# Two expert stages of a four-layer kernel: five weight slots and earlier dispatch in layer 2, woven norms and moved splits in layer 3

## The chip, the cores and the metric

The kernel runs on one core of a Trainium2 chip. Its time is device microseconds for one execution, the median of several runs; shorter is better. The profile is of one execution of the same program.

## What is computed

Four layers work on a residual stream x of 4 x 256 tokens with 128 features. Each layer is a cross attention and then a feed-forward part with 8 experts, and each part adds its result to x. The change touches the feed-forward parts of the second and third layers (called layers 2 and 3 in what follows, as a reader counts them; the reference calls them L1 and L2), and the weights of layer 3's attention.

```python
def _L1_ffn_ref(x, Wr, br, W1, b1, W2, b2):          # layer 2
    expert_idx = jnp.argmax(xf @ Wr.T + br, axis=-1)  # one expert a token
    h = jax.nn.relu(jnp.einsum('td,efd->etf', xf, W1) + b1[:, None, :])
    y = jnp.einsum('etf,edf->etd', h, W2) + b2[:, None, :]
    out = y[expert_idx, jnp.arange(xf.shape[0])]

def _L2_ffn_ref(...):                                 # layer 3
    nx = _ln(x, ln_g, ln_b)
    w = top 2 of softmax(nx @ router_w), rescaled
    h1 = _gelu(einsum('th,ehf->etf', nx, up_W) + up_b)
    s0 = _gelu(_ln(h1[0, 4] @ spec0_W + spec0_b, ln0_g, ln0_b))
    t1 = _gelu(h1[1, 5] @ spec1a_W + spec1a_b)
    s1 = _ln(t1 @ spec1b_W + spec1b_b, ln1_g, ln1_b)
    s2 = _gelu(h1[2, 6] @ spec2_W + spec2_b)
    h2 = h1 with s0, s1, s2 at experts 0, 4 / 1, 5 / 2, 6
    y = einsum('eth,te->th', h2 @ down_W + down_b, w) + x
```

## The kernel before

Every engine has its own program, written out by hand in order (pe_program, act_program, dve_program, pool_program, sp_program); semaphores with fixed counts tie them together. An instruction that waits holds up all that stand behind it on its engine. The 1024 tokens are eight tiles of 128, two halves of four tiles. PE is the matmul engine TensorE, DVE VectorE, ACT ScalarE, POOL GpSimd; SP only issues transfers.

**Layer 2's experts (RoutedExperts, stage f1).** Tokens are sorted by expert, half by half, into 11 blocks of 128 rows of one expert each. The router's logits go to PSUM bank 7 (Router.pe, L625), Router.dve makes the one-hot choice (L653 to L952), pe_ranks counts with small matmuls (L960 to L964), and dve_dispatch (L974 to L1004) makes each token's row and each block's expert. GpSimd scatters the tokens' rows to DRAM (L1014), SP loads them sorted (sp_rows, L1021), and SP loads each block's weights of its expert, up, down and bias in one transfer (sp_weights, L1034; SP reads the expert's number and waits, from the fifth block on, for the down product of the block that had the slot). pe_step runs, for block n, an up product (L1072) and then the down product (L1085) of block n - 2; ACT applies ReLU between them (L1123); DVE copies the result out (dve_step, L1132). Results are stored (L1042) and gathered back (L1050) and added to x. Row transposes (L1060) come in groups of four, four and three blocks. The first half's router and dispatch stand inside the attention before it (pe_attention12 and dve_attention12, last batch, heads 0 and 1). The second half's norm, router, ranks, and both halves' bias products stand between the blocks, at fixed block numbers (L2149 on in pe_program).

The weights of layer 3's attention (wa2, 2 MB) are one transfer, issued when layer 2's attention has ended, since wa1 lies in the same buffer. That buffer's 20 x 128 first columns hold wa1; wa2 has 32 x 128.

**Layer 3's experts (FeedForward2, stage f2).** Two groups of four experts; the tokens' two halves are separate jobs. A job is a letter, an expert and a half: U up product, Z product with the first special weights into rows (bias added by DVE, then layer norm over 512 features), R transposes of the normalised rows, A and S other special products, D down product. PE and ACT go through the list `order`. All products but R and D are made of three passes of a high and a low part (split_product, L770), 12 matmuls of 512 columns for a bank in U; the parts of weights are made by GpSimd, a cast and a subtraction (pool_expert, L1777 and L1779; pool_spec, L1788 and L1790), those of activations by DVE (dve_lows, L1934 and L1937). For Z, DVE adds the bias out of banks 6 and 7 (L1947; the third tile needs the first one's bank), takes statistics (L1950, L1953), GpSimd takes the power (pool_rstd, L1799 and L1801), and DVE normalises (dve_norm, L1962), four tiles a half. R (L1870) waits for its half's four normalisations, D is L1885. dve_first (L1915, L1919) adds the first layer norm of x to x. Before, DVE takes all rows and statistics of the first half, then those of the second, then normalises both. SP loads the special weights of a group (sp_spec, L1764) in four pieces named 0, 1a, 1b and 2 of 2048, 1024, 1024 and 2048 columns, and an expert's up and down weights (L1770) in two slots; the second group's come when the first group's last user of the buffer is done. GpSimd's order is one line of instructions, so each split stands in a queue with pool_rstd:

```python
for i in range(FeedForward2.GROUPS):
    f2.pool_expert(pool, 4 * i + 1)
    f2.pool_rstd(pool, i, 0)
    f2.pool_spec(pool, i, "1a")
    f2.pool_spec(pool, i, "1b")
    f2.pool_expert(pool, 4 * i + 2)
    f2.pool_rstd(pool, i, 1)
    f2.pool_spec(pool, i, "2")
    f2.pool_expert(pool, 4 * i + 3)
    if i == 0:
        f2.pool_spec(pool, 1, "0")
        f2.pool_expert(pool, 4)
```

**Layer 4's experts (GatedExperts)** are sorted in the same way, with five slots of 768 KB and down products one step late; the change leaves them.

## Time and profile before

| | us |
|---|---|
| median of 3 runs (lowest, highest) | 1216.61 (1210.08, 1220.96) |
| the profiled execution | 1220.82 |
| its span, first to last instruction | 1219.0 |
| PE busy | 982.2 (81%) |
| DVE busy | 717.2 (59%) |
| ACT busy | 465.2 (38%) |
| POOL busy | 222.4 (18%) |
| mean granted clock of TensorE | 0.891 |

Times in the views are microseconds from the span's start. Layer 2's experts lie between about 461 and 546, layer 3's attention behind them, layer 3's experts between about 785 and 1088. "Idle before" an instruction is put down to what ended last of what it waited for; "issue" is a wait that ended with nothing that the profile shows, such as a transfer. The granted clock is a share of TensorE's full clock of 2.4 GHz.

### The profile page before, as it was taken

How to read it: one execution, taken by the hardware profiler on the slowest of the kernel's cores; microseconds unless marked ns; L12 is line 12 of the kernel's file. 1: busy time of each engine (PE TensorE's matmuls, PEld its weight loads, DVE VectorE, ACT ScalarE, POOL GpSimd, SP SyncE). 2: the span in 40 equal slices, each digit the busy share in tenths (PEclk: the TensorE clock that was granted, in tenths of full speed). 3: DMA queues.
4: the chain of work that ended last, by engine and by line, in shares of the span. 5: the costliest groups of instructions: out<-in, count | busy, mean ns of one | idle time of the engine just before them, and what ended most of it. 6: DMA issues, size and time to landing. Idle time of an engine off the chain costs nothing.

```text
span 1219.0 us, 16890 instructions
## 1 busy us (share of the span) xinstructions
PE 982.2 (81%) x5734; PEld 746.8 (61%) x5734; DVE 717.2 (59%) x3080; ACT 465.2 (38%) x1131; POOL 222.4 (18%) x223
## 2 busy tenths in 40 slices
PE   4342742999999987688999798788989987996998
PEld 2131531899956556664655364567779776974797
DVE  4999999322266652037675866667551677346434
ACT  2223313443356553336565456523222233222331
POOL 3243324123200011101000300102140133010121
PEclk9565665899999988899999898988989989996899
DMA  7000000022100025633000000000111000000593
GB/s 268 1 1 1 1 1 1 18 87 76 46 1 1 1 79 199 183 112 147 2 1 1 1 1 1 1 1 1 52 52 52 18 18 0 18 26 1 205 326 127
DMA packets 29621, 64.87 MB, mean 53 GB/s; under 512 B 2648, under 2 KB 18784, under 8 KB 28512
## 3 DMA queue, kind: packets, MB, share of 16 engines
q1 hardware_dynamic: 27488, 59.56, 14.4%
q10 hardware_dynamic: 1024, 2.14, 0.5%
q0 software_dynamic: 1024, 2.10, 0.5%
q8 instruction: 46, 0.75, 0.3%
q14 instruction: 39, 0.32, 0.1%
HBM read 58.02 MB, written 5.77 MB: 52 GB/s over the span
## 4 chain that ended last, share of the span: by engine, by line
PE 54%; DVE 14%; ACT 6%; issue 4%; DMA 2%; POOL 2%; POOLq 0%; ACTq 0%; SPq 0%; DVEq 0%
PE ps L770 15%; PE ps L1885 5%; PE ps L830 5%; ACT a_probs L1464 5%; PE ps L1423 3%; DVE a_probs L1531 3%; DVE f_z L1962 2%; PE ps L1378 2%; PE ps L1393 2%; PE ps L1085 2%; PE ps L1341 2%; PE ps L1072 2%; PE ps L1437 2%; PE ps L1358 2%; PE ps L1244 2%
## 5 line engine op out<-in xcount | busy, mean ns | idle before, releaser
L1464 ACT ACTIVATE a_probs<-ps,a_negmax 128x320 f32<-128x320 f32 x192 | 98.7, 526 | 92.3 <-DVE a_negmax L1514 92.3
L1514 DVE TENSOR_REDUCE a_negmax<-ps 128x1 f32<-128x320 f32 x192 | 80.7, 482 | 19.4 <-PE ps L1393 18.3
L1423 PE MATMUL ps<-a_probsT,a_v 128*64 128x256 f32 (+1 forms) x576 | 81.8, 402 | 4.6 <-ACT a_oT L1480 4.6
L1409 PE MATMUL ps<-consts_sb,a_probs 128*128 128x128 f32 x384 | 71.4, 288 | 11.6 <-DVE a_probs L1531 6.1
L1393 PE MATMUL ps<-a_k,a_q 64*128 64x320 f32 x384 | 72.1, 485 | 10.2 <-ACT a_probs L1464 9.8
L559 DVE MATCH_REPLACE8 a_w<-a_top,a_w 128x64 f32<-128x64 f32 x384 | 74.9, 209 | 0.0
L1897 ACT ACTIVATE f_h<-ps,vecs_sb 128x512 f32<-128x512 f32 x64 | 44.1, 689 | 73.7 <-PE ps L770 73.4
L1531 DVE TENSOR_SCALAR a_probs<-a_probs,a_sums 128x320 f32<-128x320 f32 x192 | 68.6, 421 | 1.7
L480 PE MATMUL ps<-consts_sb,a_prob 128*128 128x128 f32 x64 | 14.8, 409 | 67.0 <-POOL a_prob L606 40.7
L1409 PEld LDWEIGHTS ps<-consts_sb,a_probs 128*128 128x128 f32 x384 | 48.0, 147 | 33.8 <-ACT a_probsT L1472 20.7
L1976 DVE SCALAR_TENSOR_TENSOR x_res<-ps,r_comb,x_res 128x128 f32<-128x128 f32 x64 | 18.0, 345 | 81.0 <-PE ps L1885 80.9
L853 DVE SCALAR_TENSOR_TENSOR x_res<-ps,r_comb,x_res 128x128 f32<-128x128 f32 x64 | 18.0, 345 | 73.5 <-PE ps L830 69.3
L1472 ACT ACTIVATE a_probsT<-ps 128x512 f32<-128x512 f32 x96 | 52.5, 610 | 21.3 <-PE ps L1410 21.3
L830 PEld LDWEIGHTS ps<-wf_sb,f_h 128*128 128x128 f32 x512 | 59.6, 192 | 1.3
L1885 PEld LDWEIGHTS ps<-wf_sb,f_h 128*128 128x128 f32 x512 | 60.1, 197 | 0.3
L1885 PE MATMUL ps<-wf_sb,f_h 128*128 128x128 f32 x512 | 60.1, 279 | 0.0
L1423 PEld LDWEIGHTS ps<-a_probsT,a_v 128*64 128x64 f32 (+1 forms) x576 | 34.0, 137 | 42.3 <-issue 36.1
L830 PE MATMUL ps<-wf_sb,f_h 128*128 128x128 f32 x512 | 59.8, 275 | 0.0
L1393 PEld LDWEIGHTS ps<-a_k,a_q 64*128 64x128 f32 x384 | 32.4, 193 | 44.7 <-ACT a_probs L1464 26.9
L840 ACT ACTIVATE f_h<-ps 128x512 f32<-128x512 f32 x64 | 37.7, 598 | 53.2 <-PE ps L770 49.2
L184 POOL TENSOR_SCALAR r<-mv 128x4 f32<-128x4 f32 x16 | 3.2, 201 | 296.1 <-DVE mv L175 295.8
L480 PEld LDWEIGHTS ps<-consts_sb,a_prob 128*128 128x128 f32 x64 | 11.8, 213 | 70.2 <-POOL a_prob L606 42.0
(283 smaller groups left out, 2418.6 us busy)
## 6 DMA issues: line engine op xcount, KB each, us to landing
wf_sb<-wf_dram SPq DMA_DIRECT2D x24, 512.0 KB, 3.4
ws_sb<-wf_dram SPq DMA_DIRECT2D x16, 768.0 KB, 4.8
ws_sb<-wf_dram SPq DMA_DIRECT2D x22, 514.0 KB, 3.8
ws_sb<-ws_dram SPq DMA_DIRECT2D x4, 1024.0 KB, 5.7
wa_sb<-wf_dram SPq DMA_DIRECT2D x5, 768.0 KB, 4.7
wa_sb<-wa_dram SPq DMA_DIRECT2D x1, 2048.0 KB, 8.2
routed_y<-wf_sb SPq DMA_DIRECT2D x8, 256.0 KB, 4.3
ws_sb<-ws_dram SPq DMA_DIRECT2D x4, 512.0 KB, 6.1
```

Source lines behind the costliest of these rows:

```text
L559: v.match_replace(k.w[:, tt, h, :], top[:, h, :], src[:, tt, h, :], imm_value=NEG).then_inc(s_top, 1)
L770: mm = nc.tensor.matmul(out, w, x, start=(n == 0), stop=(n == len(passes) - 1))
L830: mm = k.nc.tensor.matmul(k.ps[:, 4 + u % 2, t * P:(t + 1) * P], k.h[:, u % 2, f, t * P:(t + 1) * P], w[:, F + f * P:F + (f + 1) * P], sta ...
L1393: k.nc.tensor.matmul(k.ps[:, m, 0:self.KEYS], k.aq[64 * hh:64 * hh + 64, j, qt * P:(qt + 1) * P], k.ak[64 * hh:64 * hh + 64, j, :], start= ...
L1409: k.nc.tensor.transpose(k.ps[:, 4 + hh, c * S + qt * P:c * S + (qt + 1) * P], prob[:, c * P:(c + 1) * P], const(k, "ident"))
L1423: mm = k.nc.tensor.matmul(k.ps[64 * hh:64 * hh + 64, 7, 0:S], k.av[0:r, c, h * 64:(h + 1) * 64], k.apt[0:r, j % 2, hh, c, :], start=(c == ...
L1464: k.nc.scalar.activation(k.ap[:, slot, :], k.ps[:, m, 0:self.KEYS], ACT.Exp, bias=k.anm[:, slot:slot + 1], scale=1.0, accum_out=k.asm[:, s ...
L1472: k.nc.scalar.activation(k.apt[:, j % 2, hh, 0:2, :], k.ps[:, 4 + hh, :].rearrange("p (c q) -> p c q", c=2), ACT.Copy).then_inc(self.s_ta, 1)
L1514: v.tensor_reduce(k.anm[:, slot:slot + 1], k.ps[:, m, 0:self.KEYS], AX, ALU.max, negate=True).then_inc(self.s_mx, 1)
L1531: v.tensor_scalar(k.ap[:, slot, :], k.ap[:, slot, :], k.asm[:, slot:slot + 1], None, ALU.mult).then_inc(self.s_pn, 1)
L1885: mm = k.nc.tensor.matmul(k.ps[:, 4 + d % 2, tt * P:(tt + 1) * P], h[:, half, f, tt * P:(tt + 1) * P], k.wf[:, e % 2, F + f * P:F + (f + 1 ...
L1897: m = a(k.h[:, half, f, :], src, ACT.Gelu, bias=v("up_b", 4 * FC, e * FC + f), scale=1.0)
```

## The change

In layer 2: five slots of 1028 columns in place of four of 1536; the first half's router and dispatch one step earlier in the last batch of the attention; the second half's norm, router and dispatch earlier among the blocks, the bias products later; SP loads the second half's rows before that half's weights. wa2 is laid out as out, values, keys, queries, and loaded in five parts: columns 2560 to 4096 behind layer 1's loads, three parts of 512 columns at blocks 5, 7 and 9 of the second half, and the first 1024 columns behind them; the first product waits for four parts, the out product for the last (PARTS, s_wo2). In layer 3: the first group starts with U00, Z00, U01; DVE weaves rows, statistics and normalisations of both halves; statistics have their own place for each half; GpSimd's splits get other places, and one waits for the second half's norm (hatted). Kept out below: the new arguments that pass one half or single tiles, the offsets q_at, k_at and v_at, and the bank and place of the first layer norm.

```diff
@@ slots, weights of layer 3's attention
-    SLOTS = {1: 4, 3: 5}
+    SLOTS = {1: 5, 3: 5}
+    PARTS = {1: 1, 2: 4}
-                pe.wait_ge(k.s_wa[self.layer], 16)
+                pe.wait_ge(k.s_wa[self.layer], 16 * self.PARTS[self.layer])
+        if b == 0 and self.layer == 2:
+            pe.wait_ge(k.s_wo2, 16)
-    k.wexp = [k.ws2[:, j * 3 * F:(j + 1) * 3 * F] for j in range(4)]
+    w1 = 2 * F + FC
+    k.wexp = [k.ws2[:, j * w1:(j + 1) * w1] for j in range(5)]
@@ FeedForward2
-        head = ["U00", "U01", "Z00", "Z01", "U10", "U11", "R00", "R01", "D00", "D01", "A10", "A11", "Z10", "Z11",
-                "U20", "U21", "R10", "R11", "D10", "D11"]
+        heads = (["U00", "Z00", "U01", "U10", "Z01", "U11"], ["U00", "U01", "Z00", "Z01", "U10", "U11"])
+        middle = ["R00", "R01", "D00", "D01", "A10", "A11", "Z10", "Z11", "U20", "U21", "R10", "R11", "D10", "D11"]
...
+    def dve_first_rows(self, dve, i, e):
+        for tt in range(4):
+            self.dve_row(dve, i, e, 0, tt)
+            self.dve_stat(dve, i, e, 0, tt)
+        self.dve_moments(dve, i, e, 0)
+
+    def dve_second_rows(self, dve, i, e):
+        for tt in range(4):
+            self.dve_row(dve, i, e, 1, tt)
+            if tt:
+                self.dve_norm(dve, i, e, 0, (tt - 1,))
+        self.dve_norm(dve, i, e, 0, (3,))
+        for tt in range(4):
+            self.dve_stat(dve, i, e, 1, tt)
+        self.dve_moments(dve, i, e, 1)
@@ pe_program
         f1.pe_step(pe, n)
-        if n == 1:
+        if n == 0:
+            norm.pe(pe, N_F1 + 1, TR)
+        elif n == 1:
+            rt.pe(pe, 1, 1, N_F1 + 1, 7)
+        elif n == 3:
+            f1.pe_ranks(pe, 1, 7)
+        elif n == 5:
+            f1.read(pe, 1)
             f1.bias2.pe_transposes(pe, 0, 7)
-        elif n == 2:
-            norm.pe(pe, N_F1 + 1, TR)
+        elif n == 6:
             f1.bias2.pe_product(pe, 0, 7)
-        elif n == 4:
+        elif n == 8:
             f1.bias2.added(pe, 0)
-            rt.pe(pe, 1, 1, N_F1 + 1, 7)
-        elif n == 6:
-            f1.pe_ranks(pe, 1, 7)
-        elif n == f1.BLOCKS + 1:
-            f1.read(pe, 1)
             f1.bias2.pe_transposes(pe, 1, 7)
-        elif n == f1.BLOCKS + 3:
+        elif n == 9:
             f1.bias2.pe_product(pe, 1, 7)
...
+            if (i, job) == (0, ("Z", 0, 0)):
+                f2.bias2.pe_transposes(pe, 0, 4)
+                f2.pe_rows(pe, i, job, (0, 1))
+                norm.pe(pe, N_F2 + 1, 5)
+                f2.pe_rows(pe, i, job, (2,))
+                rt.pe(pe, 2, 1, N_F2 + 1, 5)
+                f2.bias2.pe_product(pe, 0, 4)
+                f2.pe_rows(pe, i, job, (3,))
+                continue
             f2.pe(pe, i, job)
@@ pe_attention12
+            if j == 0 and b == B - 1:
+                a.oT_read(pe, b - 1, a.NP - 1)
+                rt.pe(pe, layer, 0, following, PVB)
             if j + 1 < a.NP:
                 a.pe_scores(pe, b, j + 1)
...
             if j == 1 and b == B - 1:
                 rt.read(pe, layer, 0)
+                if routed:
+                    k.setup.tables_ready(pe)
+                    routed.pe_ranks(pe, 0, PVB)
+                    routed.read(pe, 0)
@@ dve_program
+    rt.dve(dve, 1, 1, 7)
+    f1.dve_onehot(dve, 1)
     for n in range(2 * f1.BLOCKS):
...
         if n == 1:
+            f1.dve_dispatch(dve, 1, 7)
+        elif n == 4:
             f1.bias2.dve(dve, 0, 7)
-        elif n == 2:
-            rt.dve(dve, 1, 1, 7)
-            f1.dve_onehot(dve, 1)
-        elif n == 4:
-            f1.dve_dispatch(dve, 1, 7)
-        elif n == f1.BLOCKS + 2:
+        elif n == 7:
             f1.bias2.dve(dve, 1, 7)
...
     norm.dve_xh(dve, N_F2 + 1)
+    dve.wait_ge(k.s_rows, 16)
+    f2.dve_row(dve, 0, 0, 0, 0)
     f2.dve_first(dve, 0)
+    f2.dve_row(dve, 0, 0, 0, 1)
     split.dve(dve, 3, N_F2 + 1)
+    f2.dve_row(dve, 0, 0, 0, 2)
+    rt.dve(dve, 2, 1, 5)
+    f2.dve_row(dve, 0, 0, 0, 3)
     f2.dve_lows(dve, 0, "U", 0, 1)
+    for tt in range(4):
+        f2.dve_stat(dve, 0, 0, 0, tt)
+    f2.dve_moments(dve, 0, 0, 0)
     f2.dve_first(dve, 1)
...
+            f2.dve_first_rows(dve, i, 0)
-        f2.dve_stats(dve, i, 0, 0)
...
-        f2.dve_stats(dve, i, 0, 1)
-        f2.dve_norm(dve, i, 0, 0)
+        f2.dve_second_rows(dve, i, 0)
...
@@ dve_attention12
+            if (b, j) == (3, 0) and routed:
+                rt.dve(dve, layer, 0, PVB)
+                routed.dve_onehot(dve, 0)
             a.dve_probsT(dve, b, j)
             if j + 1 < a.NP:
                 a.dve_normal(dve, b, j + 1)
...
+            elif (b, j) == (3, 0) and routed:
+                routed.dve_dispatch(dve, 0, PVB)
...
-            elif (b, j) == (3, 1) and routed:
-                routed.dve_dispatch(dve, 0, PVB)
@@ pool_program
+    f2.pool_expert(pool, 1)
     norm.pool(pool, N_F2 + 1)
-    for i in range(FeedForward2.GROUPS):
...
+    norm.hatted(pool, N_F2 + 1)
+    for name in ("1a", "1b", "2"):
+        f2.pool_spec(pool, 0, name)
+    f2.pool_rstd(pool, 0, 0, 0)
+    f2.pool_rstd(pool, 0, 0, 1)
+    f2.pool_expert(pool, 2)
+    f2.pool_spec(pool, 1, "0")
+    f2.pool_rstd(pool, 0, 1, 0)
+    f2.pool_rstd(pool, 0, 1, 1)
+    f2.pool_expert(pool, 3)
+    f2.pool_spec(pool, 1, "1a")
+    f2.pool_spec(pool, 1, "1b")
+    f2.pool_expert(pool, 4)
+    f2.pool_spec(pool, 1, "2")
+    f2.pool_expert(pool, 5)
...
@@ sp_program
+    k.setup.sp_wa2(sp, W1, W2)
     n = f1.BLOCKS
     for c in range(f1.SLOTS):
         f1.sp_weights(sp, 0, c)
     f1.sp_rows(sp, 0)
-    a1.ready(sp, T - 1)
-    sp.dma_start(k.wa2[:, :], k.d["wa2"]).then_inc(k.s_wa[2], 16)
     for c in range(f1.SLOTS, n):
         f1.sp_weights(sp, 0, c)
         if c == 8:
             f1.sp_store(sp, 0, 0)
+    f1.sp_rows(sp, 1)
+    a1.ready(sp, T - 1)
     for c in range(n):
         f1.sp_weights(sp, 1, c)
         if c == 0:
             f1.sp_store(sp, 0, 1)
-            f1.sp_rows(sp, 1)
         elif c == 3:
             f1.sp_store(sp, 0, 2)
+        elif c in (5, 7, 9):
+            a = 2 * F + (c - 5) // 2 * F
+            k.setup.sp_wa2(sp, a, a + F)
         elif c == 8:
             f1.sp_store(sp, 1, 0)
+    sp.dma_start(k.wa2[:, 0:2 * F], k.d["wa2"][:, 0:2 * F]).then_inc(k.s_wo2, 16)
```

## Rows read from the trace of the kernel before

**Rows 1.** TensorE's waits, 430 to 550 us: waited for, us in total, times, longest

```profile
PE ps L1072 <- issue: 12.0, 12, 3.0
PE ps L1060 <- DMA wf_sb<-routed_x: 9.0, 2, 5.2
```

**Rows 2.** TensorE's waits, 780 to 1090 us

```profile
PE ps L1870 <- DVE f_z L1962: 20.6, 4, 5.7
PE ps L770 <- DVE f_z L1947: 5.4, 5, 2.2
PE ps L209 <- DVE xhat L200: 5.3, 1, 5.3
```

**Rows 3.** The chain of work, 425 to 550 us: start, us, what

```profile
456.52 4.69 DMA wf_sb<-routed_x
...
477.47 0.99 PE ps L1072 x8
478.46 0.89 PE ps L1085 x8
...
492.39 7.01 DMA wf_sb<-routed_x
...
519.03 2.98 issue
```

**Rows 4.** The chain of work, 775 to 950 us

```profile
803.97 11.21 PE ps L770 x48
...
830.94 2.39 DVE stat L1950 x4
...
834.33 1.25 POOL r L1801
...
835.60 7.39 DVE f_z L1962 x4
```

**Rows 5.** VectorE's line L1962, 833 to 845 us: count, durations min/median/max in ns

```profile
L1962 DVE TENSOR_SCALAR f_z<-f_z,mv,r x8: 514/863/2614, 833.6 to 840.4; 128x512 f32<-128x512 f32 x8
```

**Rows 6.** Busy us by stretch: PE, PEld, DVE, ACT, POOL, granted clock, DMA share, GB/s

```profile
822.80:827.10 4.30, 4.25 (x12) 3.34 (x13) 0.59 (x1) 0.00 (x0) 0.00 (x0) 0.60 0.00 0
793.50:804.00 10.50, 10.45 (x37) 7.96 (x37) 5.40 (x13) 5.17 (x8) 0.00 (x0) 0.55 0.00 1
```

**Rows 7.** VectorE's timeline, router and dispatch of the first half, layer 2

```profile
436.22 0.19 DVE L653 TENSOR_TENSOR r_lg<-ps,rows_sb 128x32 f32<-128x32 f32 x1
...
438.08 0.18 DVE L952 CAST d_onehot<-r_comb 128x32 bf16<-128x32 f32 x1
...
442.77 0.20 DVE L974 COPY d_rank<-ps 128x40 f32<-128x40 f32 x1 [0.36 <-PE ps L964]
...
445.42 0.16 DVE L1004 CAST d_owner<-d_owner_f 1x11 uint32<-1x11 f32 x1
```

**Rows 8.** Transfers by issue: count, KB each, median us to landing

```profile
ws_sb<-wf_dram SPq DMA_DIRECT2D x22, 514.0 KB, 3.8
```

**Rows 9.** TensorE's waits, 1145 to 1206 us (layer 4's sorted experts), all of them

```profile
PE ps L1244 <- ACT f_h L1114: 1.4, 2, 0.7
```

**Rows 10.** Busy us by stretch, layer 4's sorted experts

```profile
1166.00:1168.00 2.00, 2.00 (x20) 2.00 (x19) 0.30 (x2) 0.98 (x2) 0.00 (x0) 1.00 1.09 433
```

**Rows 11.** GpSimd's timeline, first and last of four split instructions

```profile
835.47 1.04 POOL L1788 CAST f_ws_high<-ws_sb 128x1024 fp32r<-128x1024 f32 x1
...
840.30 2.40 POOL L1790 TENSOR_TENSOR ws_sb_r<-ws_sb,f_ws_high 128x1024 fp32r<-128x1024 f32 x1
```

**Rows 12.** VectorE's lines, 785 to 1046 us: count, busy us, mean ns, idle before

```profile
L1947 DVE TENSOR_TENSOR f_z<-ps,rows_sb 128x512 f32<-128x512 f32 x32 | 21.5, 686 | 31.0 <-PE ps L770 31.0
```

**Rows 13.** TensorE's timeline, transposes of one half

```profile
837.33 1.91 PE L1870 MATMUL ps<-consts_sb,f_z 128*128 128x128 f32 x16
```

**Rows 14.** GpSimd's lines, 785 to 1046 us: count, busy us, mean ns, idle before

```profile
L1790 POOL TENSOR_TENSOR ws_sb_r<-ws_sb,f_ws_high 128x2048 fp32r<-128x2048 f32 x3 | 13.7, 4569 | 0.2
L1779 POOL TENSOR_TENSOR wf_sb_r<-wf_sb,f_w_high_r 128x512 fp32r<-128x512 f32 x6 | 8.1, 1346 | 0.5
```

More of the change, by code:

```diff
@@ L1301, in __init__ @@
         self.w, self.cT = (k.wa1, k.c1T) if layer == 1 else (k.wa2, k.c2T)
-        self.wo_at = 3 * self.W if layer == 2 else 4 * self.W
+        self.q_at, self.k_at, self.v_at, self.wo_at = (self.W * i for i in ((0, 1, 2, 4) if layer == 1 else (3, 2, 1, 0)))
         self.s_in, self.s_q, self.s_qe, self.s_k, self.s_ke = s("inputs"), s("q"), s("q_out"), s("k"), s("k_out")
@@ L1340, in pe_k @@
         if j < self.NP:
-            mm = t.matmul(k.ps[:, bank, 0:self.KEYS], self.w[:, W + j * P:W + (j + 1) * P], k.at[:, :], start=True, stop=True)
+            mm = t.matmul(k.ps[:, bank, 0:self.KEYS], self.w[:, self.k_at + j * P:self.k_at + (j + 1) * P], k.at[:, :], start=True, stop=True)
         else:
@@ L1378, in pe_v @@
             k.nc.tensor.matmul(k.ps[0:r, 4 + n % 2, :], k.at[:, c * P:c * P + r],
-                               self.w[:, 2 * self.W + g * 512:2 * self.W + (g + 1) * 512], start=True, stop=True).then_inc(self.s_v, 1)
+                               self.w[:, self.v_at + g * 512:self.v_at + (g + 1) * 512], start=True, stop=True).then_inc(self.s_v, 1)
     def pe_scores(self, pe, b, j):
@@ L1729, in __init__ @@
         self.s_hi, self.s_lo, self.s_first = s("h_high"), s("h_low"), s("first_steps")
-        head = ["U00", "U01", "Z00", "Z01", "U10", "U11", "R00", "R01", "D00", "D01", "A10", "A11", "Z10", "Z11",
-                "U20", "U21", "R10", "R11", "D10", "D11"]
+        heads = (["U00", "Z00", "U01", "U10", "Z01", "U11"], ["U00", "U01", "Z00", "Z01", "U10", "U11"])
+        middle = ["R00", "R01", "D00", "D01", "A10", "A11", "Z10", "Z11", "U20", "U21", "R10", "R11", "D10", "D11"]
         tails = (["S20", "S21", "U30", "D20", "U31", "D21", "D30", "D31"],
                  ["S20", "U30", "D20", "D30", "S21", "U31", "D21", "D31"])
-        self.order = [[(o[0], int(o[1]), int(o[2])) for o in head + tails[i]] for i in range(self.GROUPS)]
+        self.order = [[(o[0], int(o[1]), int(o[2])) for o in heads[i] + middle + tails[i]] for i in range(self.GROUPS)]
         self.index, self.before_bank, last, n = {}, {}, {}, 0
@@ L1845, in pe_special, with pe_rows @@
                 .then_inc(self.s_up, 1)
-    def pe_rows(self, pe, i, job):
+    def pe_rows(self, pe, i, job, tiles=range(4)):
         k, (kind, e, half) = self.k, job
@@ L1854, in pe_rows @@
         z = self.zs.index((i,) + job)
-        for tt in range(4):
+        for tt in tiles:
             wait(pe, self.s_za, 4 * z + tt - 1)
@@ L1910, in dve_first @@
         k, v = self.k, self.k.nc.vector
-        first = k.z[:, 0, half, :].rearrange("p (t d) -> p t d", d=D)
+        first = k.z[:, 1, half, :].rearrange("p (t d) -> p t d", d=D)
         self.split.norm.first_ready(dve, half)
@@ L1938, in dve_lows, with dve_row @@
                                 ALU.subtract).then_inc(self.s_lo, 1)
-    def dve_stats(self, dve, i, e, half):
+    def dve_row(self, dve, i, e, half, tt):
         k, v = self.k, self.k.nc.vector
@@ L1944, in dve_stats, with dve_stat, dve_moments, dve_norm @@
         name = "s0_b" if e == 0 else "s1b_b"
-        for tt in range(4):
-            dve.wait_ge(self.s_z, 4 * z + tt + 1)
-            v.tensor_tensor(k.z[:, half, tt, :], k.ps[:, 6 + tt % 2, :], rows(k, name, F * i, F), ALU.add).then_inc(self.s_za, 1)
-        for tt in range(4):
-            dve.wait_ge(self.s_za, 4 * z + tt + 1)
-            v.bn_stats(k.stat[:, tt, :], k.z[:, half, tt, :]).then_inc(self.s_st, 1)
+        dve.wait_ge(self.s_z, 4 * z + tt + 1)
+        v.tensor_tensor(k.z[:, half, tt, :], k.ps[:, 6 + tt % 2, :], rows(k, name, F * i, F), ALU.add).then_inc(self.s_za, 1)
+    def dve_stat(self, dve, i, e, half, tt):
+        k = self.k
+        z = self.zs.index((i, "Z", e, half))
+        dve.wait_ge(self.s_za, 4 * z + tt + 1)
+        k.nc.vector.bn_stats(k.stat[:, 4 * half + tt, :], k.z[:, half, tt, :]).then_inc(self.s_st, 1)
+    def dve_moments(self, dve, i, e, half):
+        k = self.k
+        z = self.zs.index((i, "Z", e, half))
         dve.wait_ge(self.s_st, 4 * z + 4)
         for tt in range(4):
-            v.bn_aggr(k.mv[:, 4 * half + tt, :], k.stat[:, tt, :]).then_inc(self.s_mv, 1)
-    def dve_norm(self, dve, i, e, half):
+            k.nc.vector.bn_aggr(k.mv[:, 4 * half + tt, :], k.stat[:, 4 * half + tt, :]).then_inc(self.s_mv, 1)
+    def dve_norm(self, dve, i, e, half, tiles=range(4)):
         k, v = self.k, self.k.nc.vector
@@ L1959, in dve_norm @@
         dve.wait_ge(self.s_r, z + 1)
-        for tt in range(4):
+        for tt in tiles:
             t = 4 * half + tt
@@ L2025, in allocate @@
     k.ctxT = sb("ctxT", [P, S])
-    k.wa2, k.hh = two("wa_sb", [P, 32 * P], [P, 2, FC, 512])
-    k.wa1 = k.wa2[:, 0:20 * P]
+    k.wa2, k.hh = two("wa_sb", [P, W2], [P, 2, FC, 512])
+    k.wa1 = k.wa2[:, 0:W1]
     k.ws2, k.ws2l = two("ws2_sb", [P, 12 * F])
@@ L2258, in pe_attention12 @@
                 a.pe_qk(pe, b + 1)
-            if b == B - 1 and j == 0:
-                rt.pe(pe, layer, 0, following, PVB)
             a.pe_transposes(pe, b, j)
@@ L2325, in act_program @@
         f1.act_step(act, n)
-        if n == 1:
+        if n == 0:
+            norm.act(act, N_F1 + 1, TR)
+        elif n == 5:
             f1.bias2.act(act, 0, 7)
-        elif n == 2:
-            norm.act(act, N_F1 + 1, TR)
-        elif n == f1.BLOCKS + 1:
+        elif n == 8:
             f1.bias2.act(act, 1, 7)
```

90 lines of the change are left out of this document (35 added, 55 removed).

## The prediction, made before the change was run

> **What bounds the kernel now.** I read the waits of TensorE first, for the two stages that the change touches. In the sorted experts of layer 2 (430 to 550 us) TensorE stops 12 times before an up product with nothing but a transfer left to release it, 12.0 us, and twice, 9.0 us, for the sorted rows [rows 1]. In the experts of layer 3 (780 to 1090 us) it waits 20.6 us in four stops for the normalised rows, 5.4 us for bias sums that clear a bank, and 5.3 us for the normalised input of the second half [rows 2]. Then the chain of work: in layer 2 it runs through row transfers and TensorE, block by block [rows 3]; in layer 3 through VectorE's statistics, GpSimd's power and four normalisations that take 7.39 us in place of some 2 [rows 4, 5]. Both stages are thus bound by chains behind which TensorE stands idle, and what can be won is idle time. Last I looked at the granted clock: behind a stop of 2.2 us its mean is 0.60 over 4.3 us, which costs 1.7 us more, and behind the 5.3 us stop 0.55 over 10.5 us, 4.7 us more [rows 6]. A removed stop of over 2 us gives back its own length and some 1.7 us.
>
> **Layer 2, the start.** The router's steps begin at 436.2, the one-hot ends at 438.3, the dispatch steps run from 442.8 to 445.6 [rows 7], the rows' load starts at 456.5, when the scatter has landed, and ends at 461.2 [rows 3]. The change puts the router's 2.0 us ahead of the second head's normalisation and the dispatch's 2.8 us ahead of the third head's maxima. By the same durations the dispatch ends near 441.8, 3.8 us earlier. Against that, the logits' product now stands ahead of the second head's scores, and VectorE, for which the last heads wait, does both pieces sooner. I put the attention's end 1.0 us later (458.4 for 457.4; bounds 0 and 4.8, both pieces whole). A fifth weight load goes out beside the scatter, some 1.2 us by its share of the transfers. The rows then come at 458.6, just as TensorE is free: 2.5 us gained.
>
> **Layer 2, the blocks.** A block costs TensorE 0.98 us for an up and 0.89 for a down product, 1.87 [rows 3]. A slot's load is issued when the down product four blocks back is done, and downs run two steps late, so one step lies between issue and use. A load takes 3.8 us [rows 8]: two blocks need 1.87 + 3.8, 2.8 us a block. With five slots two steps lie between: three blocks need 5.67, 1.89 a block, so TensorE itself sets the pace, if a landing stays near 3.8 us while loads come every 1.9 us in place of 2.9. No row of this stage shows that. The nearest is layer 4's, five slots of 768 KB, where TensorE has no wait for a load in both halves [rows 9] while 433 GB/s move [rows 10]. Bounds for a landing: 3.8 us, and 7.0 us, which the second half's rows took beside loads [rows 3] (2.96 a block, as now). I take the loads' own row, and 2.0 us of delay for the stage.
>
> The second half's dispatch moves from block 6 to block 3, with norm and router ahead of it. SP issues its rows' load before the second half's weight loads, all in order, so these wait for the scatter too. Norm at block 0 meets a VectorE that has just had the attention's end: 1.5 us of wait. TensorE then needs some 28 us for the first half; scatter and rows take 22 to 29 us from its start, so of the 5.2 us stop about 1.0 is left. The gathers stay, and beside them a load cost 3.0 us [rows 3]; I leave 3.0. Layer 3's attention weights, one load of 2 MB at the attention's end, become 0.75 MB behind layer 1's loads, three parts of 256 KB beside the second half's blocks, and 0.5 MB behind them. The last part is issued with block 9 of 11 and first read after the last; the down and up products between hide it, and without them each part costs the 256 KB of half a load, under 2 us.
>
> Sum from the first rows to the next attention's first product: now 461.2 to 537.3, 76 us. New: 22 blocks at 1.87 less one down, 40.2; norms, router, ranks, bias and row transposes 8.4; the copies of the first rows 1.4; the waits above, 1.5 + 1.0 + 3.0 + 2.0. That is 57.5: 18.5 us gained, 21.0 with the start.
>
> **Layer 3, what goes.** Four times the second half's normalisations run beside GpSimd's weight splits: while four split instructions take 835.5 to 842.7 [rows 11], VectorE gets through four normalisations, one behind each, and one takes up to 2.6 us where 0.51 is the least [rows 5]. The change moves those splits away, and it weaves: the first half's normalisations go between the second half's rows. Behind the last tile's product there remain one row of 0.69 [rows 12] and two normalisations, 1.7 in sum, four statistics 2.4, moments 0.3, power 1.3, four normalisations 2.05 [rows 4, 5]: 7.8 us. TensorE has in that time one up product of 2.8 and a bias product of 1.1, elsewhere two ups, 5.6 [rows 4], and transposes of 1.9 [rows 13]: it stands 2.0, 0.3, 0.3 and 0.3 us, 2.9 in place of 20.6. The first Z now begins before the second half's norm, so of the 5.3 us stop 2.25 stays (until the low parts of the first up are there), with a fall of the clock, 1.7; the 5.4 us go. The clock gives back 4.7 at the head and five times 1.7, 13.2; 1.7 stays at the 2.0 us stop. In all 31.3 + 13.2 - 2.9 - 3.95 - 1.7 = 36.0.
>
> **Layer 3, what comes.** The splits must run somewhere, 6.5 us for 2048 columns and 3.5 for 1024 [rows 11, 14], and the pattern of one step behind each is to be charged where they now stand. Three of them, 13.5 us, start behind the second half's norm at 792 and meet five VectorE steps from SBUF (the first normalisation and its sum) that stand ahead of the second row of Z: that row comes at 807.4, and TensorE, ready at 803.3, waits 4.2 us; with a fall 5.9. The next group's first split meets the low parts of A, 3.5 us with its fall. The next group's last split and one expert's, 8.5 us, meet the low parts of that group's first up: these end at 953.8 in place of 951.1, 4.4 us with a fall. One expert's split (2.0 us with its cast [rows 14]) moves up beside the attention: 1.3. Bounds: nothing, if VectorE slips between, and 30.5, their whole length. I take the 15.1 worked out, for it is what the normalisations show [rows 5]. Net 20.9 us.
>
> **Sum.** 21.0 + 20.9 = 41.9 us from the profiled execution's 1220.8 is 1178.9. That execution ran 0.35% over the median of the runs, 1216.6, from which the forecast goes: 1175.
>
> The Trainium skill has a rule that speaks against five slots (SBUF — State Buffer, "Can I just issue two DMAs to hit both halves?"): two transfers at once land on the same 16 engines and gained 6% over one. By it the second load in flight would end no sooner, and the time would be that of the second rival. The trace speaks against it in layer 4, whose row has just been given.
>
> **Rivals.**
> *The splits meet nothing.* If transfers and VectorE's own order put its steps between the splits, the 15.1 us are not paid: 1160. For: in two of the three places a split's start hangs on a transfer, and some microseconds decide. Against: at the head the splits and the steps hang on the same norm.
> *Loads do not overlap*, so the fifth slot doesn't do what it is there for. Each block waits for one whole landing, 3.8 us: 83.6 us for 22 and the norm's 1.5, 9 more than the 76 now; with the start's 2.5 and layer 3's 20.9 that is 1202. Half way, at 7.0 us with two in flight, a block takes 2.96, the stage 66.6 with the norm, and the time is 1184. For: the rows' 7.0 us beside loads [rows 3]. Against: [rows 9, 10].
> *The splits lie on the path in full.* They cost 30.5 and one more fall of the clock, 17 more than forecast: 1192. For: a normalisation held for 2.6 us [rows 5]. Against: at each place TensorE still has other products.
> *Slower: the loads choke.* One mechanism in layer 2: with two loads, rows and parts in flight, a landing grows past 11.6 us. Three blocks then need 13.5 us, 4.5 a block, and the stage takes 24 us more than now, which eats layer 3's 20.9 and the start's 2.5. At 13 us it is 5.0 a block and 1228. For: nothing nearer than the rows' 7.0 us. Against: it needs three times the 3.8 us [rows 8] at rates that layer 4 passes [rows 10].
>
> **How the numbers follow.** Forecast, 1163 to 1184 around 1175: 0.55. Splits meet nothing: 0.13. Loads half or wholly behind one another, 1184 to 1202: 0.15. Splits in full: 0.12. Slower: 0.05. The range leaves out the far ends of the first two rivals and the last: 1157 to 1199. A change of 1%, 12 us, is about what a measurement of this kernel can tell from none. Forecast, first and third rival and most of the second lie below 1204: faster 0.91. Within 1%, where two rivals come together: 0.05. Slower: 0.04.
>
> **What would show it.** Right: no stop of about a microsecond before the up products of layer 2, a pace near 1.9 us; the first rows taken some 2.5 us earlier against the attention's start, the second half's landed about when TensorE asks; stops before the transposes of layer 3 of 3 us in sum, normalisations at 0.5 us; a new stop of some 4 us before the last tile of the first Z, smaller ones at the first group's second Z and the second group's first. Wrong: a pace of 2.9 us or more, normalisations still over 1 us, or new stops of over 15 us in layer 3.

## The result, and the profile after

The changed kernel takes 1177.06 us (median of 4 runs, 1168.5 to 1180.5), the kernel before in the same comparison 1213.99: a ratio of 0.9682, 95% interval 0.9641 to 0.9723. The forecast was 1175 of 1216.6, a ratio of 0.966. By the medians 36.9 us are gained of a forecast 41.6. The profiled execution spans 1176.2 us where that of before, one of the longer ones of its kernel, spans 1219.0: the table splits the 42.8 us between these two executions.

| stretch of TensorE's program | before | after | gained | forecast |
|---|---|---|---|---|
| up to the values projection of the last batch in layer 2's attention (L1378, now L1390) | 427.68 | 427.02 | 0.66 | - |
| from there to layer 2's first row transposes | 33.58 | 30.03 | 3.55 | 2.5 |
| row transposes to layer 3's attention | 76.00 | 59.03 | 16.97 | 18.5 |
| layer 3's attention | 247.92 | 248.37 | -0.45 | -1.3 |
| layer 3's experts | 302.67 | 282.09 | 20.58 | 22.2 |
| layer 4 | 131.15 | 129.66 | 1.49 | - |

The lines of the two stages, as busy us by stretch (PE, PEld, DVE, ACT, POOL, granted clock, DMA share, GB/s), first of the kernel before, then of the changed one:

```profile
461.26:537.26 76.00, 57.46 (x421) 53.25 (x422) 14.11 (x65) 30.93 (x98) 9.60 (x12) 0.89 0.57 180
785.18:1087.85 302.67, 269.58 (x1452) 230.07 (x1450) 166.26 (x360) 91.14 (x131) 63.36 (x50) 0.94 0.06 22
...
457.05:516.08 59.03, 50.60 (x422) 47.79 (x421) 16.56 (x77) 31.00 (x98) 10.83 (x14) 0.97 0.68 217
764.45:1046.54 282.09, 263.59 (x1452) 224.88 (x1451) 161.58 (x360) 89.57 (x131) 59.52 (x48) 0.96 0.07 23
```

Layer 2's stage was at a mean clock of 0.89 before, with TensorE busy for 57.46 us with the same products; now it is 0.97 and 50.60 us. So 6.9 of the 17.0 us gained there are products that now run at the upper of the clock's two levels (1.2 and 2.4 GHz), with fewer stops ahead of them. Now TensorE's waits, first of layer 2's stage (457 to 516 us), then of layer 3's experts (764 to 1046.5), each with us in total, times, longest:

```profile
PE ps L1082 <- issue: 3.7, 5, 1.1
PE ps L215 <- DVE xhat L206: 1.9, 1, 1.9
PE ps L1070 <- DMA wf_sb<-routed_x: 1.5, 1, 1.5
PE ps L1082 <- ACT f_h L1124: 1.4, 2, 0.7
...
PE ps L780 <- issue: 5.3, 1, 5.3
PE ps L1883 <- DVE f_z L1983: 3.8, 4, 2.1
PE ps L780 <- DVE f_z L1959: 3.7, 2, 3.5
PE ps L780 <- POOL ws_sb_r L1804: 3.0, 1, 3.0
PE ps L780 <- DVE f_h_r L1950: 2.6, 1, 2.6
```

Against [rows 1] the twelve stops before up products (12.0 us) are five (3.7), and of 9.0 us for sorted rows 1.5 are left; the norm's stop of 1.9 is new. Against [rows 2] the 20.6 us before the transposes of normalised rows are 3.8. But 5.3, 3.5 and 3.0 us are new, all before products of layer 3. Two of these lines name something that cannot be the cause as it stands ("issue", and a split of weights which that product does not read): what VectorE does shortly before each shows it. VectorE's timeline (start, us, line, operation) at the three places:

```profile
775.12 0.69 DVE L1959 TENSOR_TENSOR f_z<-ps,rows_sb 128x512 f32<-128x512 f32 x1 [3.73 <-PE ps L780]
775.73 9.19 DVE L1928 TENSOR_SCALAR f_z<-x_res,mv,r 128x128 f32<-128x128 f32 x4
784.95 0.69 DVE L1932 TENSOR_TENSOR x_res<-x_res,f_z 128x512 f32<-128x512 f32 x1
785.56 0.68 DVE L1959 TENSOR_TENSOR f_z<-ps,rows_sb 128x512 f32<-128x512 f32 x1
...
832.95 7.33 DVE L1950 TENSOR_TENSOR f_t_r<-f_t,f_t_high 128x512 fp32r<-128x512 f32 x2
...
913.42 5.13 DVE L1947 CAST wa_sb_r<-f_h 128x512 fp32r<-128x512 f32 x2 [0.30 <-ACT f_h L1910]
918.46 1.75 DVE L1950 TENSOR_TENSOR f_h_r<-f_h,wa_sb_r 128x512 fp32r<-128x512 f32 x1
```

and GpSimd's at the same times:

```profile
771.45 1.04 POOL L1802 CAST f_ws_high<-ws_sb 128x1024 fp32r<-128x1024 f32 x1 [1.77 <-DVE xhat L206]
...
780.32 4.51 POOL L1804 TENSOR_TENSOR ws_sb_r<-ws_sb,f_ws_high 128x2048 fp32r<-128x2048 f32 x1
...
834.87 4.86 POOL L1804 TENSOR_TENSOR ws_sb_r<-ws_sb,f_ws_high 128x2048 fp32r<-128x2048 f32 x1
...
912.89 4.62 POOL L1804 TENSOR_TENSOR ws_sb_r<-ws_sb,f_ws_high 128x2048 fp32r<-128x2048 f32 x1
```

Four small normalisations that take 1.09 us elsewhere in this trace take 9.19 while splits run; two subtractions of 1.28 take 7.33; two casts of 0.75 take 5.13, and each ends within about a microsecond after a split instruction has ended (784.8, 839.7, 917.5). Only then come the row or the low parts that TensorE waits for; it goes on at 786.39, 840.38 and 922.78. These are the collisions that the prediction charged, at the places that it named. The clock behind the stops, by stretch:

```profile
786.30:792.50 6.20, 6.11 (x15) 4.84 (x16) 4.38 (x25) 1.72 (x3) 0.00 (x0) 0.53 0.00 0
840.00:843.40 3.40, 3.02 (x7) 2.45 (x8) 2.23 (x6) 0.00 (x0) 0.00 (x0) 0.52 0.00 0
922.80:930.00 7.20, 7.20 (x20) 5.68 (x21) 5.02 (x10) 0.00 (x0) 0.00 (x0) 0.60 0.01 2
```

With length times missing clock, 2.9, 1.6 and 2.9 us: the three stops cost 11.8 us themselves and 7.4 behind them.

### The profile page after: what moved, and what is told of

The parts are those of the page before. It is cut to its first block, busy times and chain, and to the rows that moved or that the text cites. A ratio compares the mean times of both kernels' runs of the same rounds, so it can differ in the third digit from the quotient of the medians.

```text
span 1176.2 us, 16901 instructions
## 1 busy us (share of the span) xinstructions
PE 962.3 (82%) x5734; PEld 730.8 (62%) x5734; DVE 713.8 (61%) x3080; ACT 463.2 (39%) x1131; POOL 220.4 (19%) x223
## 3 DMA queue, kind: packets, MB, share of 16 engines
q0 software_dynamic: 1024, 2.10, 0.5%
q10 hardware_dynamic: 1024, 2.14, 0.5%
## 4 chain that ended last, share of the span: by engine, by line
PE 55%; DVE 14%; ACT 7%; issue 2%; DMA 2%; POOL 2%; SPq 0%; ACTq 0%; DVEq 0%
PE ps L780 15%; ACT a_probs L1478 5%; PE ps L840 5%; PE ps L1898 4%; PE ps L1435 4%; PE ps L1254 3%; DVE a_probs L1545 3%; PE ps L1095 3%; PE ps L1390 2%; PE ps L1405 2%; PE ps L1353 2%; PE ps L1451 2%; PE ps L1421 2%; PE ps L1370 2%; DVE a_negmax L1528 1%
## 5 line engine op out<-in xcount | busy, mean ns | idle before, releaser
L490 PEld LDWEIGHTS ps<-consts_sb,a_prob 128*128 128x128 f32 x64 | 11.8, 213 | 71.5 <-POOL a_prob L616 43.7
```

## The experiments

Ratios are to the kernel before, beside 0.9682 for the changed kernel. "Layer 2's stage" is from the first row transposes to the next attention's first product; it took 59.0, 56.5, 57.4, 57.4, 58.7 and 57.6 us in six executions that have the change's layer 2 unaltered (the changed kernel and runs 1, 2, 6, 7, 8), a mean of 57.8. The changed kernel's own 59.0 is the longest of them.

**1. A change that changed nothing.** The table `SLOTS = {1: 5, 3: 5}` was set back to 4 for layer 2.

> The changed kernel with four weight slots in layer 2 in place of five, all else kept. Theory (a slot's turn sets the pace: two blocks need a landing and 1.87 us): about a landing of 4 us, so 2.9 us a block again, a dozen stops of about a microsecond before up products in place of five with 3.7 us in sum, clock of the stage back near 0.9: 9 to 16 us over the changed kernel, some 1189. Rival (the earlier dispatch and the earlier rows made the gain, the slot none): at most 3 us more, 1180 or less, and no more than 5 us of such stops.

Measured 1179.99 us, 0.9716 (0.9656 to 0.9775). That says nothing for the rival: layer 2 takes its number of slots from the length of the list `k.wexp`, which still had five, and the trace shows five loads issued ahead of the rows. The run is a second execution of the changed kernel and shows how far two of them differ. The experiment was made again as run 5.

**5. Four slots.**

```diff
-    SLOTS = {1: 5, 3: 5}
+    SLOTS = {1: 4, 3: 5}
-    k.wexp = [k.ws2[:, j * w1:(j + 1) * w1] for j in range(5)]
+    k.wexp = [k.ws2[:, j * w1:(j + 1) * w1] for j in range(4)]
```

> The changed kernel with four weight slots in layer 2, the list of slots itself shortened (the run before changed only a table of sizes that this stage does not read, and was the changed kernel again). Theory (a slot's turn sets the pace: two blocks need a landing and 1.87 us): some 2.9 us a block again, a dozen stops of about a microsecond before up products where the changed kernel has five of 3.7 us in sum: 9 to 16 us over the changed kernel, some 1189. Rival (the earlier dispatch and rows made the gain, the slot none): at most 3 us more, and no more than 5 us of such stops.

Measured 1186.75 us, 0.9765 (0.9717 to 0.9814); layer 2's stage took 68.0 us. Its waits:

```profile
PE ps L1082 <- issue: 11.2, 11, 1.8
```

and its weight loads, transfers by issue (count, KB, median us to landing):

```profile
ws_sb<-wf_dram SPq DMA_DIRECT2D x22, 514.0 KB, 3.7
```

The changed kernel's:

```profile
ws_sb<-wf_dram SPq DMA_DIRECT2D x22, 514.0 KB, 5.4
```

The stops are back, and the slot is worth 10 us of the stage. But the landings tell that the loads do not simply overlap: 3.7 us with four slots, 5.4 with five. By the turn of a slot, two blocks in 1.87 + 3.7 give 2.8 us a block, three in 1.87 + 5.4 give 2.4. The second half of the changed kernel ran at that (from the up product at 495.48 to that at 513.40 seven blocks, 2.56 us each, 2.4 without the row and norm transposes between). But this is not the only limit that gives that pace. In the 14 us that end 6 us ahead of the next attention, the 16 engines that move data are busy for 0.97 of the time with five slots, at 308 GB/s, and for 0.80 with four, at 270 (the last two numbers of a line):

```profile
496.08:510.08 14.00, 10.45 (x88) 9.81 (x87) 4.21 (x18) 6.39 (x22) 5.08 (x6) 1.00 0.97 308
...
507.21:521.21 14.00, 9.11 (x74) 8.23 (x72) 4.24 (x18) 6.00 (x21) 3.02 (x4) 1.00 0.80 270
```

With five slots, loads, parts and stores leave next to no transfer time idle there, so a longer landing is what a queue at busy engines would give. No run separates this from the slot's turn.

**10. Five slots alone**, in the kernel before: its list of slots shortened in width and lengthened to five, nothing else.

> The kernel before with five weight slots in layer 2 and nothing else of the change. Theory (slots and dispatch need each other: the first half ends earlier, but its follower's rows come when they came): stops before up products fall from 12.0 to 3 to 5 us, the first half ends some 5 us earlier and the stop for the second half's rows grows from 5.2 to 9 or 10 us: 4 to 8 us less than before, 0.993 to 0.997 of it. Rival (the slots act alone): the row stop stays near 5 us and 10 to 13 us are gained, 0.989 to 0.992.

Measured 1204.3 us, 0.9901 (0.9871 to 0.9932). Its waits in layer 2's stage:

```profile
PE ps L1060 <- DMA wf_sb<-routed_x: 10.2, 2, 6.7
PE ps L1072 <- issue: 2.2, 3, 1.1
```

Theory and rival split the result. The stops before up products fell below the 3 to 5 us of the theory, and the stop for the second half's rows grew by 1.5 us and not by 4 or 5. (SP issues those rows behind the second half's first weight load, whose slot now comes free earlier; that this is why was not tried.) Layer 2's stage took 64.9 us for 76.0. The gain is the rival's: the slot acts nearly alone.

**4. The second half's dispatch three blocks later**, with its norm and router and both bias products, five slots kept.

```diff
-        if n == 0:
+        if n == 3:
             norm.pe(pe, N_F1 + 1, TR)
...
-        elif n == 3:
+        elif n == 6:
             f1.pe_ranks(pe, 1, 7)
```

> The changed kernel with the second half's norm, router, dispatch and both bias products of layer 2 three blocks later (dispatch behind block 6, as before the change), five slots kept. Theory (scatter and rows take 18.8 us from the ranks product, whatever stands beside them): the second half's rows come 5 to 6 us later, the stop before their transposes grows from 1.5 to some 6.5 us, the norm's stop of 1.9 goes, the clock falls behind the stop: 4 to 6 us more, 1181 to 1183. Rival (the rows' way is set by loads and the weight queue, not by the dispatch): the stop stays under 3 us and the time within 2 us of 1177.

Measured 1179.52 us, 0.9727 (0.9665 to 0.9789). Its waits:

```profile
PE ps L1070 <- DMA wf_sb<-routed_x: 4.5, 1, 4.5
PE ps L1082 <- issue: 1.7, 5, 0.5
```

The row stop grows by 3.0 us (the theory had 5), but the stage takes 58.4 us, inside the spread of the unaltered ones: the norm's stop goes, and while TensorE waits for rows the loads run ahead, so that 2.0 us of load stops go as well (1.7 us are left, where executions with the change's layer 2 unaltered have 3.3 to 5.4). The intervals of this run and of the changed kernel overlap; moving the second half's dispatch is worth at most a few us here.

**11. The first half's router and dispatch at their old places** in the attention (logits behind the second head's scores, ranks behind the first head's values).

> The changed kernel with the first half's router and dispatch of layer 2 back at their old places in the attention. Theory (the first rows end their way 3.8 us after an earlier dispatch): a stop of 3 to 4 us before the first row transposes, 3 to 4 us more, 1180 to 1181. Rival (it is taken up further on, by loads that then have landed): the stop appears, but the next attention starts within 1 us of where the changed kernel starts it, and the time stays within 1.5 us of 1177.

Measured 1181.19 us, 0.9736 (0.9681 to 0.9791). A stop of 4.0 us stands before the first row transposes, which against the values projection of the last batch come 3.4 us later; the stage behind them takes 58.3 us, inside the spread. From the values projection to the next attention it is 91.7 us, against 89.1 in the changed kernel's trace, its longest, and 86.8 to 88.7 in runs 1, 2, 6, 7 and 8. So the traces are the theory's, and nothing is seen to be taken up behind the stop; the medians, 4.1 us apart, agree but their intervals overlap.

**3. The attention's weights behind the loads** and not between them.

```diff
-        elif c in (5, 7, 9):
-            a = 2 * F + (c - 5) // 2 * F
-            k.setup.sp_wa2(sp, a, a + F)
...
+    for a in (2 * F, 3 * F, 4 * F):
+        k.setup.sp_wa2(sp, a, a + F)
```

> The changed kernel with the three 256 KB parts of layer 3's attention weights taken out from between the second half's weight loads of layer 2 and issued behind them. Theory (the parts fill the queue, and that is why landings grew to 5.4 us and the second half ran at 2.4 us a block): the four stops of 3.6 us in the second half fall to about 1 us, but the parts land some 2 us after the next attention asks for them: within 3 us of 1177. Rival (landings are long because five loads overlap, parts or not): the stops stay at 3 to 4 us, and the late parts come on top, 2 to 5 us more.

Measured 1176.48 us, 0.968 (0.9621 to 0.9739). The load stops went from 3.7 to 2.9 us, and the parts came in time: no wait before the attention. The median landing is 4.8 us, and the transfer engines' share in the same 14 us 0.90. The parts explain little of the long landings, and the medians show no difference between the two places.

**7. The splits at their old places**, behind the powers, with the weave kept.

> The changed kernel, weave kept, with GpSimd's splits back behind the powers, as in the kernel before (expert 1 stays early). Theory (a normalisation is held behind each split instruction): the second half's four normalisations take 7 us again, the stops before the transposes rise from 3.8 us to 16 to 22, while the three new stops (3.5, 3.0, 5.3) go: by 4 falls of 1.7 against 7.3 for the three, 3 to 10 us more, 1180 to 1187. Rival (the weave gives slack enough, wherever the splits stand): the stops before the transposes stay under 6 us and the three stops go, 1158 to 1163.

Measured 1192.88 us, 0.9828 (0.9779 to 0.9878). The waits:

```profile
PE ps L1883 <- DVE f_z L1983: 26.2, 4, 7.5
```

and VectorE there:

```profile
809.59 7.38 DVE L1983 TENSOR_SCALAR f_z<-f_z,mv,r 128x512 f32<-128x512 f32 x4 [0.90 <-POOL r L1814]
```

The four normalisations take 7.38 us again, as in [rows 4, 5], and the stops before the transposes are larger than in the kernel before, weave or not. The three new stops of 3.5, 3.0 and 5.3 us are gone, as expected. The time is 5.9 us over the theory's upper end, as the stops came out over its 16 to 22 us.

**6. No weave**, the splits where the change put them.

```diff
         for tt in range(4):
             self.dve_row(dve, i, e, 1, tt)
-            if tt:
-                self.dve_norm(dve, i, e, 0, (tt - 1,))
-        self.dve_norm(dve, i, e, 0, (3,))
         for tt in range(4):
             self.dve_stat(dve, i, e, 1, tt)
         self.dve_moments(dve, i, e, 1)
+        self.dve_norm(dve, i, e, 0)
```

> The changed kernel without the weave: VectorE takes the second half's four rows and statistics, then normalises the first half, then the second; GpSimd's splits stay where the change put them. Theory (the four long stops before the transposes came from the splits beside the normalisations, and the first half's normalisations fit beside GpSimd's power): the stops before the transposes rise from 3.8 us to at most 7 in sum, 0 to 4 us more, 1177 to 1181. Rival (the weave made the gain): 2 us or more at each of four halves, 8 us of stops more and falls of the clock behind them, 1187 or over.

Measured 1178.98 us, 0.969 (0.963 to 0.9749). The waits in layer 3's experts:

```profile
PE ps L780 <- issue: 8.3, 2, 5.3
PE ps L780 <- DVE f_z L1959: 3.7, 2, 3.5
PE ps L780 <- DVE f_h_r L1950: 2.6, 1, 2.6
PE ps L1883 <- DVE f_z L1983: 1.8, 2, 1.3
```

The stops before the transposes do not rise, they fall from 3.8 to 1.8 us: the first half's four normalisations stand beside GpSimd's power, where VectorE would wait, and not ahead of the statistics. With run 7 this settles what took the 20.6 us away: that the splits left, not the normalisations between the rows. (The first half's rows and statistics in turn stand in both runs.)

**2. Splits kept from VectorE's steps.** The first layer norm of x stands behind the last row of the first Z; the next group's split 0 behind expert 3; its split 2 behind expert 5.

```diff
-    f2.dve_first(dve, 0)
     f2.dve_row(dve, 0, 0, 0, 1)
...
     f2.dve_row(dve, 0, 0, 0, 3)
+    f2.dve_first(dve, 0)
...
-    f2.pool_spec(pool, 1, "0")
...
     f2.pool_expert(pool, 3)
+    f2.pool_spec(pool, 1, "0")
...
-    f2.pool_spec(pool, 1, "2")
     f2.pool_expert(pool, 5)
+    f2.pool_spec(pool, 1, "2")
```

> The changed kernel with three of GpSimd's splits kept from VectorE's steps: the first layer norm of the first half (VectorE) stands behind the last row of the first Z, the next group's split 0 stands behind expert 3, and its split 2 behind expert 5. Theory (the three new stops of 3.5, 3.0 and 5.3 us in layer 3 are VectorE steps held behind split instructions): at most 1 us of them is left, the falls of the clock behind them (2.9, 1.4 and 3.0 us by the granted clock) go too, 16 to 19 us less, 1158 to 1161. Rival (TensorE waits there for something else, a transfer or ScalarE): the stops stay within 1 us of their size and the time within 5 us of 1177.

Measured 1168.37 us, 0.9616 (0.9564 to 0.9669), half of what was expected. The 3.5 and 3.0 us are gone, but two stops stand in layer 3 that were not there:

```profile
PE ps L780 <- issue: 5.2, 2, 3.4
```

The 3.4 us are the old collision with expert 5's split and the start of split 2. The other 1.8 us come round a corner: a subtraction of 32 columns on VectorE, 0.19 us in the changed kernel, takes 2.78 beside split 2, and ScalarE's timeline shows the router's exponential waiting for it,

```profile
782.93 2.78 DVE L671 TENSOR_TENSOR r_pr<-r_lg,r_mx 128x32 f32<-128x32 f32 x1
...
785.75 0.23 ACT L643 ACTIVATE r_pr<-r_pr 128x32 f32<-128x32 f32 x1 [4.24 <-DVE r_pr L671]
```

and with it every Gelu of the next up product.

**8. Two more splits moved**, by waits on VectorE's low parts.

```diff
+    f2.low_done(pool, 0, "U", 2, 1)
+    f2.pool_spec(pool, 0, "2")
     f2.pool_expert(pool, 3)
...
+    f2.low_done(pool, 1, "U", 0, 1)
     f2.pool_expert(pool, 5)
     f2.pool_spec(pool, 1, "2")
```

> As the run with quiet splits, and two splits moved on: the first group's split 2 waits until the low parts of the third expert's second half are made (behind the powers, ahead of expert 3), and expert 5 with the second group's split 2 waits for the low parts of that group's first two ups. Theory (the two stops left there, 1.8 and 3.4 us, are steps of VectorE behind these splits, the first one by way of the softmax that ScalarE waits for): both go, with the fall behind the longer one some 7 to 9 us less than that run, 1159 to 1162. Rival (the splits only meet other steps at the new places): within 3 us of it, 1166 or more.

Measured 1165.47 us, 0.9594 (0.9549 to 0.964). Both stops fall to 0.4 us or less, as the theory has it, but split 2 is now late for its own product, and this time the line names the true cause:

```profile
PE ps L780 <- POOL ws_sb_r L1804: 4.9, 1, 4.9
```

The time is nearer the rival: 2.9 us less than run 2, with intervals that overlap.

**9 and 12. A split beside rows from PSUM**, without the weave; run 8's place for the first group's split 2 is left empty.

```diff
     f2.pool_rstd(pool, 0, 0, 0)
+    f2.first_added(pool, 1)
+    f2.pool_spec(pool, 0, "2")
     f2.pool_rstd(pool, 0, 0, 1)
```

> As the quieter run, without the weave, and with the first group's split 2 between the two halves' powers, behind the second layer norm of x, where VectorE has only rows from PSUM to take. Theory (rows that VectorE reads from PSUM are not held behind a split, and the weave gains nothing): the stop of 4.9 us before the first special product with split 2 goes, the stops before the transposes fall from 3.8 to about 1.8 us, a fall of the clock goes: 7 to 10 us less than that run, 1156 to 1159. Rival (the rows are held as well): stops of 3 us or more in the second half's first Z, and the time stays over 1162.

Measured 1161.71 us, 0.955 (0.9495 to 0.9605). The stop of 4.9 us is gone and the stops before the transposes are 1.8, as the theory has it. Layer 3's experts took 264.1 us, 9.0 less than in run 8, but layer 2's stage 61.9, and the median fell by only 3.8. The four times are two near 1157.6 and two near 1165.8 us, and the trace is of one of the longer. The same kernel ran once more:

> The kernel with split 2 beside the rows once more, for what it gained less than expected: layer 3 took 9.0 us less than in the quieter run, the median only 3.8. Theory (the loads of layer 2, which this edit does not touch, differ from execution to execution): layer 2 from its first rows to the next attention takes 56.5 to 59 us again, as in six executions of the same code, and the median lies at 1157 to 1161, 0.951 to 0.956 of the kernel before. Rival (the edit itself slows layer 2): 61 us or more there again and 1161 or over.

Measured 1156.08 us, 0.9505 (0.9477 to 0.9533), layer 2's stage 57.9 us, layer 3's experts 264.1. VectorE's timeline in this last run,

```profile
796.22 1.42 DVE L1963 TENSOR_TENSOR f_z<-ps,rows_sb 128x512 f32<-128x512 f32 x2
800.03 0.69 DVE L1963 TENSOR_TENSOR f_z<-ps,rows_sb 128x512 f32<-128x512 f32 x1 [2.39 <-PE ps L780]
```

beside GpSimd's,

```profile
795.65 1.90 POOL L1802 CAST f_ws_high<-ws_sb 128x2048 fp32r<-128x2048 f32 x1 [0.34 <-DVE x_res L1932]
797.62 4.61 POOL L1804 TENSOR_TENSOR ws_sb_r<-ws_sb,f_ws_high 128x2048 fp32r<-128x2048 f32 x1
```

shows rows taken out of PSUM in 0.69 us each while a split runs, where casts, subtractions and normalisations from SBUF above waited for its end. Not every step from SBUF does. Later in this run statistics, which read SBUF, take the same 0.69 us beside a split as without one:

```profile
916.07 0.69 DVE L1970 BATCH_NORM_STATS2 stat<-f_z 128x6 f32<-128x512 f32 x1
...
914.44 4.61 POOL L1804 TENSOR_TENSOR ws_sb_r<-ws_sb,f_ws_high 128x2048 fp32r<-128x2048 f32 x1
```

This is what the Trainium skill says of the two engines (SBUF — State Buffer, "Who interferes with whom"): a VectorE instruction with at most one input in SBUF, outside the modes that use both ports, does not contend with GpSimd, and one with two inputs there does. Here the rows have one input in SBUF and one in PSUM, and the trace agrees: 0.69 us beside a split of 4.61, against 7.33 for two subtractions with both inputs in SBUF. The casts and normalisations, held with one input there (5.13 and 9.19 us), would by that rule be in such a mode, which no run here shows. This version is the fastest of the study: by its two runs 4.5 and 5.0% under the kernel before, and 1.4 and 1.8% under the changed one.

## Why the prediction came out as it did

**What the forecast had right.** The places and the signs: where each stop goes, which splits meet which steps, and that the clock gives back with the stops. The stages came out at 3.55, 16.97 and 20.58 us for 2.5, 18.5 and 22.2. The 1.5 us of layer 4 and 0.66 ahead of layer 2 stand in the difference of the two executions and in no term of the sum. That the time itself came out within 2 us owes something to the kernel before, whose median was 2.6 us lower in this comparison than the one the forecast went from.

**The start of layer 2.** 2.5 us forecast, 3.55 measured: the attention's last product came 0.5 us later and not 1.0, and the rows were there when TensorE asked. Run 11 gives 3.4 of it back.

**"If a landing stays near 3.8 us."** This step failed: a landing takes 5.4 us with five slots. It lies within the bounds of 3.8 and 7.0, and the 2.0 us put down for loads were 3.7, with no 3.0 us of gathers to add. So the waits summed to 8.5 us (1.9 norm, 1.5 rows, 3.7 loads, 1.4 ScalarE), where 8.9 had been allowed with the copies; the 1.5 us that the stage is over its forecast lie in the products, busy for 50.6 us and not 48.6. In runs 1, 2 and 6, where the stage's mean clock is 1.00 and not 0.97, the same products take 49.1 to 49.2, so most of this is the clock. The term came out by an allowance, not by the mechanism as it was put. Here one slot more gained the stage 18% in pace (68.0 against 57.8 us) while a landing grew by 46%, so it lies between full overlap and none: in the stretch shown at run 5 the further load found transfer time that lay idle, until 0.97 of it was taken. The rule of the Trainium skill that the prediction weighed (SBUF — State Buffer, "Can I just issue two DMAs to hit both halves?") rests on two transfers to tiles at partitions 0 and 64, at once, which gained 6% over one and count there as one behind the other. The trace agrees in part: the landing grows, but the gain is three times as large.

**The second half's dispatch.** That its stop falls from 5.2 to 1.0 us was right (1.5), but what that was worth was not tested in the forecast: run 4 takes the move back, and the stage does not get longer beyond its spread, because waiting for rows lets loads run ahead. With run 5 and run 10, about 10 of the stage's 17 us are the fifth slot's.

**"And it weaves."** The forecast put the loss of the stops before the transposes down to two reasons, the splits that leave and the weave. Only the first holds. Run 7 has the weave and 26.2 us of stops, run 6 has none and 1.8. The weave moved four normalisations from a time in which VectorE waits for GpSimd's power to one ahead of the statistics that this power needs. The order of the head (U00, Z00, U01) did what was forecast: of the 5.4 and 5.3 us 0.2 and 2.6 are left, for 0 and 2.25, beside the 3.5 us of the first collision. No run takes this order back.

**What came.** Forecast 15.1 us: 5.9 at the head, 3.5 before the second Z of the first group, 4.4 in the second group's head, 1.3 in the attention. Measured, stops with their clock: 6.4, 4.6, 8.2 and 0.45, or 19.6. (The attention's 0.45 is that of one execution; in runs 1, 2, 6, 7 and 8 it is 0.7 to 2.2.) The third term was mis-sized. I had the low parts of the first up held until 953.8, 2.7 us more; in the trace two casts and a subtraction were held one after the other for the whole of split 2 and part of expert 5, 5.3 us of stop and 2.9 of clock. Against it, what went was larger than 36.0: by subtraction 20.6 + 19.2 = 39.8 us. Two errors of some 4 us cancelled, so that the net of layer 3 came out is luck.

**The rivals.** "The splits meet nothing" named 1160; runs 2, 8, 9 and 12 show what that needs, and run 12 gets below it, since the stops before the transposes fall as well. "Loads do not overlap" is wrong as a whole, but a landing of 5.4 us is half way to the 7.0 of its milder form.

Left open: what makes a landing take 5.4 us with five slots. It comes with the slot: run 10, with nothing else of the change, has 5.0. The transfer engines at 0.97 point to a queue there, and the parts explain at most 0.8 us of the stops (run 3); stores, rows and gathers that share the engines were not taken away one by one.

## What to carry to other kernels

Before weaving steps of VectorE, look at what GpSimd runs beside them: here casts, normalisations and two-input subtractions from SBUF waited for the end of a whole GpSimd instruction, while rows from PSUM and statistics did not, so place long GpSimd work beside the latter, and follow each moved split to the steps that it meets next, those that ScalarE waits for too. A further buffer slot shortens the turn, but measure the landing again with it. An experiment that shows no effect is worth a look at whether the edit reached the code it was meant for.

## What was not expected of the hardware

One VectorE step of 32 columns, held behind a split for some 2.6 us, made most of a wait of 4.24 us on ScalarE and by way of it stopped TensorE for 1.8. And the same layer 2 code took 56.5 to 61.9 us from execution to execution (58 us in most). The stops for weight loads differ (3.3 to 5.4 us), and the products' own busy time more: 49.1 us where the stage's mean clock was 1.00, 53.8 in run 9, where it was 0.92. That is as large as several of the effects looked for here, so stages were compared in the traces beside the medians.
